# A fused chain of four residual layers: own instruction orders for the second couple and the last couple

**Profiler page.** One profiled execution on the slowest core, in us unless ns is written; L12 is line 12 of the kernel. 1 busy time (PEld: TensorE's weight loads), 2 busy tenths in 40 slices (PEclk: granted clock), 3 DMA queues, 4 the chain that ended last, 5 costly groups with the idle time before them and its releaser, 6 DMA issues.

```text
span 866.9 us, 15477 instructions
## 1 busy us (share of the span) xinstructions
PE 858.4 (99%) x4620; PEld 796.1 (92%) x4620; DVE 681.1 (79%) x1900; ACT 385.2 (44%) x859; POOL 248.4 (29%) x343
## 2 busy tenths in 40 slices
PE   9999999999999999999999999999999999999998
PEld 8888888888888889899999999999999999999997
DVE  5994555665484736699999999999999999999996
ACT  5563334444355733443534534534534435445343
POOL 3411000001001123542533524524415415325330
PEclk9999999999999999999999999999999999999999
DMA  9524696659787756556656656656656666566564
GB/s 330 205 86 141 166 256 187 189 187 330 230 281 229 158 161 162 163 181 174 203 170 183 190 178 191 201 171 189 207 155 189 196 185 188 177 178 195 174 187 147
DMA packets 120393, 166.24 MB, mean 192 GB/s; under 512 B 33142, under 2 KB 79990, under 8 KB 120310
## 3 DMA queue, kind: packets, MB, share of 16 engines
q1 hardware_dynamic: 120310, 165.26, 63.7%
HBM read 128.78 MB, written 42.73 MB: 198 GB/s over the span
## 4 chain that ended last, share of the span: by engine, by line
PE 92%; DVE 2%; POOL 2%; SPq 2%; DMA 1%; issue 1%; ACT 0%; DVEq 0%; POOLq 0%; ACTq 0%
PE ps_w L2168 15%; PE ps_d L2160 14%; PE ps_o L2067 13%; PE ps_d L2168 11%; PE ps_d L2089 10%; PE ps_o L2089 9%; PE ps_o L2181 5%; PE ps_d L2175 4%; PE ps_s L2067 4%; PE ps_o L2205 3%; PE ps_s L2211 1%; PE ps_w L2175 1%; PE ps_w L2062 1%; DMA t<-md_main 1%; DMA mdraw<-t 1%
## 5 line engine op out<-in xcount | busy, mean ns | idle before, releaser
L1511 DVE TENSOR_TENSOR stat_lo<-stat_raw,stat_hi 128x512 fp32r<-128x512 f32 (+1 forms) x150 | 149.4, 1016 | 46.4 <-ACT stat_hi L1040 37.2
L1040 ACT ACTIVATE stat_hi<-stat_raw 128x512 fp32r<-128x512 f32 (+1 forms) x150 | 115.3, 789 | 61.8 <-DVE stat_raw L1529 39.8
L888 POOL TENSOR_TENSOR stat_raw<-stat_raw,ident 128x128 f32<-128x128 f32 x36 | 26.9, 750 | 254.6 <-DMA stat_raw<-stat 254.6
L933 POOL TENSOR_TENSOR w_lo<-mdraw,w_hi 128x512 fp32r<-128x512 f32 x32 | 41.5, 1298 | 159.7 <-ACT w_hi L1040 159.7
L2160 PE MATMUL ps_d<-w_hi,stat_hi 128*128 128x392 f32 x240 | 81.5, 339 | 0.0
L2160 PE MATMUL ps_d<-w_hi,stat_lo 128*128 128x392 f32 x240 | 81.4, 339 | 0.0
L2160 PE MATMUL ps_d<-w_lo,stat_hi 128*128 128x392 f32 x240 | 81.3, 339 | 0.0
L2067 PE MATMUL ps_o<-chunk_hi,stat_hi 128*128 128x512 f32 x168 | 65.5, 390 | 0.0
L2067 PE MATMUL ps_o<-chunk_lo,stat_hi 128*128 128x512 f32 x168 | 65.4, 389 | 0.0
L2067 PE MATMUL ps_o<-chunk_hi,stat_lo 128*128 128x512 f32 x168 | 65.4, 389 | 0.0
L1040 ACT ACTIVATE rows_hi<-rows_raw 128x512 fp32r<-128x512 f32 x50 | 31.4, 627 | 55.5 <-DMA rows_raw<-u 26.9
(11 more groups left out here) (303 smaller groups left out, 2552.0 us busy)
## 6 DMA issues: line engine op xcount, KB each, us to landing
up<-tu SPq DMA_DIRECT2D x124, 256.0 KB, 4.3
stat_raw<-x SPq DMA_DIRECT2D x33, 512.0 KB, 3.3
mdraw<-t SPq DMA_DIRECT2D x124, 136.0 KB, 2.5
out<-outb SPq DMA_DIRECT2D x30, 512.0 KB, 4.3
stat_raw<-stat SPq DMA_DIRECT2D x52, 256.0 KB, 3.2
stat_raw<-stat SPq DMA_DIRECT2D x26, 512.0 KB, 4.9
rows_raw<-x SPq DMA_DIRECT2D x30, 256.0 KB, 3.2
chunk_raw<-mov SPq DMA_DIRECT2D x24, 256.0 KB, 5.4
```

The lines of the kernel that those rows point to most:

```text
L888: return nc.gpsimd.tensor_tensor(out=own, in0=own, in1=ident[:, :], op=ALU.add)
L933: nc.gpsimd.tensor_tensor(out=lower_w, in0=rows, in1=upper_w.bitcast(F32), op=ALU.subtract).then_inc(pool_md, 1)
L1040: return nc.scalar.activation(dst, src, ACT.Copy)
L1511: return nc.vector.tensor_tensor(out=dst, in0=src, in1=rounded.bitcast(F32), op=ALU.subtract)
```

**Starting point.**

| what | value |
|---|---|
| time, median of 3 | 869.94 us |
| the profiled execution's own time | 868.69 us |
| its span | 866.9 us |
| TensorE (PE) busy | 858.4 us, 99% of the span |
| VectorE (DVE) busy | 681.1 us, 79% |
| ScalarE (ACT) busy | 385.2 us, 44% |
| GpSimd (POOL) busy | 248.4 us, 29% |
| granted TensorE clock, mean of the span | 1.0 of full speed |
| the chain that ended last | PE 92%, DVE 2%, POOL 2% |
| `hidden_rows` of tile b1 in the last couple, on DVE | 838.60 to 840.13 us |
| `place_udb` to the end of `place_b` in the last couple, on POOL | 840.26 to 841.47 us |
| last three output pieces of tile a: bias additions, and stores issued | 862.88 to 864.22 us, and 863.37 to 864.79 us |
| a store of 208 KB, one of 96 KB, issue to landing | 2.1 us, 1.9 us |

**Computes.**

```python
x = x + _L0_cond_ref(x, itok_B_0_7, W, Wr, A, B)    # dense 1024x1024, and the top 2 of 8 experts of rank 16
x = x + _L1_cond_ref(x, itok_B_0_15, weights)        # a 64x64 mix of the rows of each batch entry
x = x + _L2_cond_ref(x, A, B, itok_B_4_50)           # rank 16 adapter, chosen by batch entry
x = x + _L3_cond_ref(x, itok_B_0_23, W, b, As, Bs)   # dense 1024x1024 with bias, and a rank 16 adapter
```

**Modification.** In couple 1, ScalarE rounds h2 of tile a1 ahead of its fourth operand sum instead of behind that sum and the gathered weights. In couple 0, GpSimd places the expert rows of tile b ahead of the first identity addition. In the last couple VectorE makes the rank rows of b1 later (behind the gates of b, its hidden sum and the rest of a) and the hidden sum of b ahead of `plain_lo(a)`; TensorE does the second expert product of b after the first mixed piece; and the last tile's three pieces go in the order 1, 2, 0 on TensorE, VectorE and in the stores.

```diff
@@ stores, last couple
-                for n in range(3):
+                for n in (1, 2, 0):
                     sp.wait_ge(dve_out[n], TURN_A + 1)
                     sp.dma_start(out[a][:, OX[n]], outb[:, OX[n]]).then_inc(st_last, 16)
@@ GpSimd, first()
                 ud_lo(1)
+                place_b(1)
                 mix_identity(0)
-                place_b(1)
@@ ScalarE, fore(j, fin)
                 for n in range(len(S_ORDER)):
+                    if not fin and at(n, len(S_ORDER) - 1):
+                        h2_hi(a1)
                     s_hi(j, n)
                 md_hi(b)
-                h2_hi(a1)
+                if fin:
+                    h2_hi(a1)
                 ud_hi(b)
                 h2T_copy(a1)
@@ VectorE, fore
-            def fore(j, fin):
+            def fore(j, fin, ending=False):
@@
                 hidden_total(a)
-                hidden_rows(b1)
+                if not ending:
+                    hidden_rows(b1)
@@ VectorE, last(j)
-                fore(j, True)
+                fore(j, True, True)
                 add_bias(a1)
                 gate(b)
+                hidden_sum(b)
                 plain_lo(a)
-                hidden_sum(b)
+                hidden_rows(b1)
                 hidden_total(b)
                 La_raw(j)
                 h2_lo(b1)
@@
-                for n in range(3):
+                for n in (1, 2, 0):
                     bias_piece(TURN_A, n, outb)
@@ TensorE, last(j)
                 experts(b, plain_bank(b)[:, HL:WCOLS], YP).then_inc(pe_xp, 1)
-                pe.wait_ge(dve_La_raw, j + 1)
-                experts(b, ps_x[:, 0:SH], YR, True).then_inc(pe_Rb, 1)
                 pe.wait_ge(dve_yp, a + 1)
                 winograd(plain_bank(a), S[0], T1, True, front)
                 ranks2(b1)
@@
                 mixed_piece(TURN_B, b, 0).then_inc(pe_h, 1)
+                pe.wait_ge(dve_La_raw, j + 1)
+                experts(b, ps_x[:, 0:SH], YR, True).then_inc(pe_Rb, 1)
                 h3_rows(b1)
@@
-                for n in range(3):
+                for n in (1, 2, 0):
                     ranks(h3T, up3, TURN_A, n).then_inc(pe_out[n], 1)
```

**After the run.** Run time stayed within half a per cent, down by 0.17%.

The changed kernel takes 868.38 us (median of 21 runs, 867.59 to 870.33) against 869.84 us for the kernel before (21 runs beside them, 868.94 to 871.16). The ratio is 0.9983, 95% interval 0.9977 to 0.9989: 1.5 us or 0.17% less, with 1.0 to 2.0 us in the interval.

What follows compares the result with a forecast made beforehand. The prediction took TensorE, 99% busy, to bound the kernel, so that its few waits count. Its terms, 0.9 + 0.3 + 0.2 + 0.2 - 0.1 = 1.5 us saved, gave 868.4 us, range 867.6 to 869.2.

Steps and rivals of the forecast that it cites:

- Couple 1: Second couple: h2 rounded two to three microseconds earlier lets the transposes end before TensorE asks, minus 0.9 us.
- Couple 0: First couple: GpSimd's expert rows come about half a microsecond earlier and cover TensorE's 0.3 us wait, minus 0.3 us.
- Last couple, VectorE's order: Last couple: the 0.7 us wait for the hidden sum goes, but TensorE waits nearly as long on gated rows; counted 0.
- Last couple, second expert product put later: Last couple on TensorE: the later product fills the 0.2 us wait for y_raw, minus 0.2 us.
- Tail, output pieces in another order: End of kernel: the last store has 96 KB in place of 208 KB and lands 0.1 to 0.2 us sooner.
- The 0.1 us set aside for a loss in the last couple: Last couple: perhaps plus 0.1 us, since GpSimd's expert rows now also hang on the late rank rows.
- the forecast's way to a slower kernel: Last couple: late rank rows hold GpSimd's list, expert rows over 2 us late, TensorE stands still, 870.8 us; slower 0.03.

**Why the prediction was right.**

The main cause of the measured 1.5 us (869.84 to 868.38 us, ratio 0.9983) is that h2 of the second couple is rounded ahead of ScalarE's fourth sum: alone it took the kernel from 870.60 to 869.10 us (0.9984, 0.9975 to 0.9993), and in its trace, as in that of the full change, the gap on TensorE ahead of the matmul that reads h2T (the transposed h2) shrinks by 1.08 us. The second cause is the later second expert product in the last couple, 0.48 us by the trace of that edit alone. The forecast was 868.4 us, 0.17% less. The total came out, but one of its terms missed and others were off in size:

- **Couple 1: 0.9 us forecast for an earlier rounded h2, 1.08 us found** (1.00 against the three other traces with the old order). The mechanism held: VectorE had idled 2.13 us for the rounded h2, ScalarE stood idle for 1.60 us ahead of its fourth sum and could round h2 there, and the fourteen couples after it kept their pace (470.06 us before, 470.03 after). The size was read from a row of waits, which counts from the modelled end of the matmul before (0.35 us); the pipelined successor would have started 0.19 us after it, so such a row is 0.16 us short.
- **Couple 0: 0.3 us forecast, nothing found.** This is the step that failed, "expert rows come about half a microsecond earlier, which covers the 0.3 us wait". In the trace of the full change they came 0.5 us earlier against TensorE's work and the wait went, but at its next dense product TensorE waited 0.51 us, for the weights of tile 2. From the hidden product of tile 1 to that product it takes 8.03 us on average with the new order (three traces) and 8.01 us without (four). With this edit alone the kernel stayed at 0.9996 (0.9987 to 1.0005). The load of those weights may begin only when the expert rows are placed, and it did begin earlier, but it took 5.39 us until ScalarE could round the weights instead of 4.78. Why it took longer is not known; over all traces it varied by 0.75 us, more than the 0.3 us that was forecast, so a small gain can't be ruled out.
- **Last couple, VectorE's order (rank rows later, hidden sum earlier): nothing, as forecast.** The 0.7 us wait for the hidden sum went and a wait of 0.95 us for the rest of the gated rows came, since 1.4 us of rank rows were put behind the first and ahead of the second: the rest was taken at 846.18 us, 8.45 us after TensorE's gated rows of tile 30, as against 846.10 and 8.42 us. With this order alone the kernel stayed at 0.9999 (0.9990 to 1.0008). With the rank rows put behind the gated rows on VectorE, and behind the expert rows on GpSimd, on top of the full change, that wait vanished, the time was 0.9971 of the kernel before (0.9959 to 0.9983), and the last couple was another 0.73 us shorter in the trace.
- **Last couple, second expert product put later: 0.2 us forecast, 0.48 us found.** Again the wait was read short: the row said 0.22 us, but from the start of the transpose to the product behind it it took 0.49 us and now takes 0.02, as the transpose is shown 0.27 us long. With the 0.09 us that VectorE's order costs, the last couple of the full change is 0.38 us shorter. Alone, the move shortened the last couple by 0.48 us in the trace; timed, 0.9993 (0.9984 to 1.0002).
- **Tail, output pieces in another order: 0.1 to 0.2 us forecast and 0.2 put into the sum, about 0.1 us found.** From the last transpose to the end it is 5.3 us in the two kernels with the new order of pieces and 5.4 in the five with the old one. This edit was not run alone.
- **The 0.1 us set aside for a loss in the last couple** is there, 0.09 us with the VectorE order alone, and in part as forecast: GpSimd's expert rows, which now stand behind the late rank rows, were done at 846.58 us in the full change, 5.1 us later than before, and TensorE's expert product started 0.06 us behind them. So the forecast's way to a slower kernel, expert rows over 2 us late, did come about, but TensorE wanted them only then: it cost hundredths of a microsecond.

So the total owes something to luck: 0.3 us in couple 0 and 0.1 in the tail did not come, and 0.2 and 0.3 us came that two wait rows had left out. The gains sum to 1.08 + 0.38 + 0.1 = 1.56 us in one pair of traces, against 1.46 us by the medians of 21 runs each. The same two traces also differ by 0.50 us the other way in couple 0, most of it a wait for weights ahead of anything that the change moves, so the sum agrees with the clock no better than to some tenths.

**What to carry to other kernels.**

A wait that you remove on the bounding engine is worth no more than the time until the next thing that engine lacks; follow each other engine's list to that thing before you count the gain. Moving a step out from ahead of one wanted result pays only if it is not put ahead of the next wanted one: here 1.4 us of work moved from before the first to before the second brought nothing, and put behind both it brought 0.7 us. Measure such changes by stretches between landmarks on the bounding engine, for the prologue alone varied by 1.6 us between executions (327.51 to 329.10 us), more than the whole change.

**What the runs showed of the hardware.**

- A wait row of TensorE understates its cost by the overlap of two matmuls. A 128x416 matmul shows 0.35 us and the next starts 0.19 us after it; a 128x128 transpose shows 0.27 us and the next starts 0.02 us after it. Gaps listed with 0.92 and 0.22 us cost 1.08 and 0.48 us.
- The steady part is far more even than the rest: 469.90 to 470.08 us over fourteen couples in seven traces, while the load of one tile's weights, in couple 0, reached ScalarE 4.8 to 5.5 us after the buffer came free.
- GpSimd's rounding of 128x64 expert rows took 0.23 to 0.24 us in four traces of couple 0 and 0.34, 0.56 and 0.85 us in three others, in kernels whose GpSimd list is the same there or differs by one swap. The starts of the steps say the same: the next one started 0.31 us after it in the kernel before and 0.94 us in the one with the rank rows behind the gated rows. What slowed it was not looked into.
